# Attention over sequences taken two at a time in a fused transformer block: keys of a pair in one product, the 257th keys in the opening

## The chip, the cores and the metric

The kernel runs on one core of a Trainium2 chip. The metric is the device time of one execution in microseconds. The kernel before was timed in three runs. Besides the times there is one execution taken by the hardware profiler; all rows below are from it, with times counted from the start of its span. TensorE multiplies matrices (a product loads a 128x128 stationary operand and streams up to 512 moving columns into a bank of PSUM), VectorE, ScalarE and GpSimd do the rest, and SyncE issues most DMAs. The engines run their own instruction streams and meet at semaphores.

## The reference

One block of a transformer over 32 sequences of 32 tokens, width 512. The part that the change touches is the first sublayer, a cross attention of 16 heads of 32, in which each sequence attends to 257 keys of its own context; scores, softmax and mix are per sequence and head.

```
Q = split_heads(layernorm(x) @ W_q + b_q)     # 32 x 32 tokens, all at once
K = split_heads(ctx @ W_k + b_k)              # per sequence: 257 keys
V = split_heads(ctx @ W_v + b_v)
scores = Q K^T / sqrt(32), masked over the keys
x = x + (softmax(scores) V) @ W_o + b_o
x = x + retention(layernorm(x))               # not touched by the change
x = x + ffn(layernorm(x))                     # weights rounded to -1, 0, 1 by their mean magnitude
```

All of it is float32. The kernel keeps that precision by splitting each operand of a large product in a high and a low part (type float32r) and summing three products: high by high, high by low, low by high.

## The kernel before

**Opening.** The tokens are normalised and transposed (`turn_x`), the queries of all sequences projected (`project_queries` 0 to 7, twelve products of 512 columns each), the three weight matrices split in high and low parts (ScalarE writes the high, VectorE the low), and the values of all 257th keys are projected at once in fp32 and kept in HBM. At the start TensorE multiplies the identity by itself for a while (`keep_running`).

**The attention stage** goes over the 32 sequences one at a time; TensorE, ScalarE, VectorE, GpSimd and SyncE each have a loop over them, and TensorE's and VectorE's loop bodies hold two sequences.

- SyncE loads a context, 514 KB, to `raw` (one buffer) once VectorE has split the one before, and the sequence's last value row to `v_last`.
- VectorE splits it (`split_context`: a cast of `raw` to the high part at L1194, a subtraction for the low part at L1196) into one of two buffers, a sequence ahead.
- TensorE (`sequence`, with `product` at L232) projects the keys: for each of four blocks of 128 output features twelve products of 258 moving columns (257 keys and one of padding), the weights stationary. Then it transposes the mix of two sequences back (L477), projects the first 128 values (twelve products of 512 columns, the context stationary), transposes the probabilities of the sequence before in eight pieces (`turn`, L455), projects the second 128 values, mixes the values of the sequence before (`mix`, L469), and multiplies queries and keys (`score`, L446).
- ScalarE keeps each block of keys with its bias (`keep_keys`, L806) and of values (L816), takes the exponentials (L811), and keeps the turned probabilities (L821). In the order before, the exponentials of a sequence stand two ahead of the first block of keys of the next and two behind it.
- VectorE masks the scores as soon as they are there (`mask_scores`, L1242), takes the reciprocal of the sums (L1248), keeps the finished output of two sequences back (`keep_output`, L1272), splits the next context, weighs the last value (L1256), and adds and scales the mix (`keep_mixed`). `mix` on TensorE waits for `OT_kept`, the semaphore of `keep_output`, since both use bank 3.
- GpSimd copies the queries of a sequence (`pick_queries`, L1042) once the scores of two sequences back are done. Between these copies it prepares the feed-forward weights, which are loaded in sixteen chunks: for the first eight ScalarE sums the magnitudes (`sum_magnitudes`, L842; one ahead of each of sequences 2 to 9) and GpSimd loads the next chunk once a sum is done (`pass_chunk`); then GpSimd reduces the sums over the partitions (`scale_weights`); and for chunks 8 to 15 it rounds in three steps (`quantise_chunk`: L1080, L1082, the queries of the next sequence in between, L1085).

**After it** come the output projection, the retention sublayer and the feed-forward sublayer. Their weights are loaded towards the end of the attention stage: the output weight follows the last loads of SyncE, and ScalarE and VectorE split it ahead of, and during, the last sequence.

Of the kernel before, what the change touches and what calls it, by code (L numbers as in the profile page):

```python
# [31 lines left out]
P = 128  # L32
B, S, D = 32, 32, 512
KEYS = 257
KPAD = KEYS + 1
# [16 lines left out]
def build_block(nc, x, ctx_t, last_t, mask, ident, decay,  # L52
                w_xq, w_xk, w_xv, w_xo, w_q, w_k, w_v, w_g, w_o, w_1, w_2,
                b_xq, b_xk, b_xv, b_xo, b_g, b_o, gamma, beta, b_1, b_2, last_values, out):
    with ExitStack() as stack:
# [63 lines left out]
        at = R + 24768  # L119
        vals = sb("vals", [2, 2, D], F32, at)  # L120
# [4 lines left out]
        assert at + 22 * K + 4 * KEYS <= R + 48 * K  # L125
# [5 lines left out]
        raw = sb("raw", [C, KPAD], F32, at + 6208)  # L131
# [43 lines left out]
        last_projected, last_kept, last_stored = sem("last_projected"), sem("last_kept"), sem("last_stored")  # L175
        q_projected, q_kept = sem("q_projected"), sem("q_kept")
# [81 lines left out]

        O_BANK = (0, 1, 7)
# [9 lines left out]
        def _(sp):  # L269
# [22 lines left out]
            sp.wait_ge(inputs_set, 2)  # L292
            sp.dma_start(raw[:, :, 0:KEYS], ctx_t[:, :, 0, :].rearrange("c p k -> p c k")).then_inc(context_landed, 16)
# [10 lines left out]
            load_last(0, 0)  # L304

            def load(b, par):
                sp.wait_ge(context_split, b)
                sp.dma_start(raw[:, :, 0:KEYS],
                             ctx_t[:, :, bass.ds(b, 1), :].rearrange("c p b k -> p c (b k)")).then_inc(context_landed, 16)
                if later(b - 1):  # L310
                    sp.wait_ge(last_weighed, b - 1)
                load_last(b, par)

            load(1, 1)
            with sp.Fori(1, B // 2) as i:
                load(2 * i, 0)
                load(2 * i + 1, 1)
            sp.wait_ge(ffn_step, 24)
# [44 lines left out]
        def _(pe):  # L363
# [52 lines left out]
            project_queries(6)  # L416
            project_queries(7)
            pe.wait_ge(weights_low, 3)

            def project_keys(b, par):  # L420
                pe.wait_ge(context_split, b + 1)
                for m in range(C):
                    if m == 0 and later(b):
                        pe.wait_ge(keys_kept, 4 * b)
                    if m in (1, 2) and later(b):
                        pe.wait_ge(values_kept, 2 * b - 2 + m)
                    if m == 3:
                        pe.wait_ge(keys_kept, 4 * b + 1)
                    product(pe, bank[m % 3][:, 0:KPAD], lambda i, c: wk[i][:, c, m * P:(m + 1) * P],
                            lambda j, c: ctxs[par][j][:, c, :]).then_inc(keys_projected, 1)  # L430

            def project_values(b, par, half):
                pe.wait_ge(keys_kept, 4 * b + 2 + half)
                product(pe, bank[1 + half][:, :], lambda i, c: ctxs[par][i][:, c, half * P:(half + 1) * P],
                        lambda j, c: wv[j][:, c, :]).then_inc(values_projected, 1)

            def score_inputs(b):
                pe.wait_ge(queries_picked, b + 1)
                pe.wait_ge(keys_kept, 4 * b + 4)

            def score(b, par):

                for g in range(C):
                    for r in range(HG):
                        rows, place = slice(DH * r, DH * (r + 1)), (r + g) % HG
                        last = pe.matmul(bank[4 + g][S * place:S * (place + 1), 0:KEYS], qs[par][rows, g, :],  # L446
                                         kT[rows, g, :], start=True, stop=True)
                    last.then_inc(scores_ready, 1)
# [30 lines left out]
            def sequence(b, par):  # L479

                project_keys(b, par)
                if later(b - 1):
                    turn_mixed(b - 2)
                project_values(b, par, 0)
                if later(b):
                    turn(b - 1)
                project_values(b, par, 1)
                score_inputs(b)
                if later(b):
                    mix(b - 1, 1 - par)  # L490
                score(b, par)

            sequence(0, 0)
            sequence(1, 1)
            with pe.Fori(1, B // 2) as i:
                sequence(2 * i, 0)
                sequence(2 * i + 1, 1)
# [257 lines left out]
        def _(act):  # L755
# [48 lines left out]
            def keep_keys(b, m):  # L804
                act.wait_ge(keys_projected, 4 * b + m + 1)
                act.activation(kT[:, m, :], bank[m % 3][:, 0:KEYS], ACT.Identity,  # L806
# [7 lines left out]
            def keep_values(b, par, half):  # L814
                act.wait_ge(values_projected, 2 * b + half + 1)
                act.activation(vals[:, par, half, :], bank[1 + half][:, :], ACT.Copy).then_inc(values_kept, 1)  # L816
# [6 lines left out]
            def sequence(b, par):  # L823
                if later(b):
                    exponentiate(b - 1, 0)
                    exponentiate(b - 1, 1)
                keep_keys(b, 0)
                if later(b):
                    exponentiate(b - 1, 2)
                    exponentiate(b - 1, 3)  # L830
                for m in range(1, C):
                    keep_keys(b, m)
                keep_values(b, par, 0)
                if later(b):
                    keep_turned(b - 1)
                keep_values(b, par, 1)
# [8 lines left out]
            sequence(0, 0)  # L845
            sequence(1, 1)
            with act.Fori(1, C + 1) as i:
                sum_magnitudes(2 * i - 2, 0)
                sequence(2 * i, 0)
                sum_magnitudes(2 * i - 1, 1)  # L850
                sequence(2 * i + 1, 1)
            with act.Fori(C + 1, B // 2 - 1) as i:
                sequence(2 * i, 0)
                sequence(2 * i + 1, 1)
            sequence(B - 2, 0)
            act.wait_ge(queries_picked, B)
            split_weight(3)
            sequence(B - 1, 1)
# [17 lines left out]
            act.wait_ge(keys_projected, C * B)  # L876
# [140 lines left out]
        def _(pool):  # L1017
# [18 lines left out]
            pool.wait_ge(q_kept, 2 * C)  # L1036

            def pick_queries(b, par, half):
# [58 lines left out]
            pool.wait_ge(last_projected, 1)  # L1097
# [61 lines left out]
        def _(dve):  # L1159
# [29 lines left out]
            def split_context(b, par):  # L1189
                dve.wait_ge(context_landed, 16 * b + 16)  # L1190
                if later(b - 1):
                    dve.wait_ge(values_projected, 2 * (b - 1))
                high, low = ctxs[par]
                dve.tensor_copy(high[:, :, :], raw[:, :, :]).then_inc(context_high, 1)  # L1194
                dve.wait_ge(context_high, b + 1)
                dve.tensor_tensor(low[:, :, :], raw[:, :, :], high[:, :, :].bitcast(F32),  # L1196
                                  ALU.subtract).then_inc(context_split, 1)
# [442 lines left out]
```

## Time and profile before

| | |
|---|---|
| timed runs | 737.45, 738.5, 739.69 us; median 738.5 |
| span of the profiled execution | 735.1 us, granted clock 1.000 throughout |
| around the span | 3.4 us, by the median; the profiled execution has no time of its own beside its span |
| TensorE busy | 714.3 us, 97% of the span |
| VectorE, ScalarE, GpSimd busy | 396.5, 322.7, 221.8 us (54, 44, 30%) |
| key products, 128x258, three kinds of 512 each | 147.5, 144.5, 144.1 us busy |
| value products, 128x512, three kinds of 256 each | 106.0, 101.2, 100.8 us busy |
| attention stage | first key product at 43.3 us, last scores end at about 486.5 us |

Busy times of matmuls count the whole length of each record. Records of neighbouring products overlap, as the next starts while the last rows of the one before drain; what a product costs is the distance between two starts. A line of a timeline gives the start in us, the length, the engine, the line of the kernel, the operation with what it writes and reads, and how many equal ones were merged; in square brackets stands how long the engine had been idle and for whom it waited.

### The profile page before, as it was taken

The page shows a single profiled execution, that of the slowest core. Times are in us where ns is not written, and L with a number is a line of the kernel's source. Part 1 is how long each engine was busy: PE and PEld are TensorE (multiplying, and loading weights), DVE is VectorE, ACT ScalarE, POOL GpSimd, SP SyncE. Part 2 cuts the span into 40 slices and gives each one's busy share as a digit, 9 for nine tenths or more (in the row PEclk, how much of TensorE's full clock was granted, in tenths as well). Part 3 has the DMA queues.
Part 4 walks back from the last instruction along what each step waited for, and adds up shares of the span by engine and source line. Part 5 has one row for each costly group of instructions (what it writes and reads, how often), then busy time and mean ns, then how long its engine had stood idle before and what let it go on. Part 6 is the DMA issues. An engine that isn't in the chain of part 4 may idle for free.

```text
span 735.1 us, 18604 instructions
## 1 busy us (share of the span) xinstructions
PE 714.3 (97%) x7411; PEld 582.7 (79%) x7426; DVE 396.5 (54%) x1084; ACT 322.7 (44%) x697; POOL 221.8 (30%) x175
## 2 busy tenths in 40 slices
PE   7999999999999999999999999999998999999987
PEld 7788888888888888888888888877776667766743
DVE  5623323323675355255253233258577988897886
ACT  4425456455444444444443443555225424423434
POOL 1150001000996656655540000001323242233120
PEclk9999999999999999999999999999999999999999
DMA  7215332432123222222112112435001022102301
GB/s 258 93 33 188 137 117 98 143 110 101 32 93 118 89 90 63 90 79 67 40 35 62 32 33 63 168 123 206 38 1 30 8 51 50 31 19 50 45 1 43
DMA packets 49352, 57.48 MB, mean 78 GB/s; under 512 B 17808, under 2 KB 38544, under 8 KB 48048
## 3 DMA queue, kind: packets, MB, share of 16 engines
q1 hardware_dynamic: 45328, 40.25, 18.1%
q0 software_dynamic: 3328, 16.78, 6.3%
q8 instruction: 15, 0.25, 0.1%
q10 hardware_dynamic: 672, 0.13, 0.1%
q14 instruction: 9, 0.07, 0.0%
HBM read 51.19 MB, written 2.16 MB: 73 GB/s over the span
## 4 chain that ended last, share of the span: by engine, by line
PE 84%; DVE 6%; issue 5%; ACT 2%; POOL 2%; DMA 1%; SPq 0%; DVEq 0%; ACTq 0%; POOLq 0%
PE bank L232 64%; PE bank L455 4%; PE bank L616 3%; PE bank L469 3%; PE bank L446 3%; PE bank L655 2%; POOL X L1094 1%; PE bank L392 1%; PE bank L576 1%; PE bank L563 1%; DMA stage<-in_w_xo 1%; PE bank L551 1%; DVE s_sb L1421 1%; DVE h_max L1428 1%; DVE h_sb L1405 1%
## 5 line engine op out<-in xcount | busy, mean ns | idle before, releaser
L232 PE MATMUL bank<-ctx_high,wk_high 128*128 128x258 f32 x512 | 147.5, 288 | 0.6 <-DVE ctx_low L1196 0.5
L232 PE MATMUL bank<-ctx_low,wk_high 128*128 128x258 f32 x512 | 144.5, 282 | 0.0
L232 PE MATMUL bank<-ctx_high,wk_low 128*128 128x258 f32 x512 | 144.1, 281 | 0.0
L232 PEld LDWEIGHTS bank<-ctx_high,wk_high 128*128 128x128 f32 x512 | 96.7, 189 | 14.3 <-issue 13.0
L232 PE MATMUL bank<-wv_high,ctx_high 128*128 128x512 f32 x256 | 106.0, 414 | 0.0
L816 ACT ACTIVATE vals<-bank 128x512 f32<-128x512 f32 x64 | 38.2, 597 | 144.3 <-PE bank L232 144.3
L232 PE MATMUL bank<-wv_low,ctx_high 128*128 128x512 f32 x256 | 101.2, 395 | 0.0
L232 PE MATMUL bank<-wv_high,ctx_low 128*128 128x512 f32 x256 | 100.8, 394 | 0.0
L232 PEld LDWEIGHTS bank<-ctx_low,wk_high 128*128 128x128 f32 x512 | 96.7, 189 | 0.0
L232 PEld LDWEIGHTS bank<-ctx_high,wk_low 128*128 128x128 f32 x512 | 96.4, 188 | 0.0
L806 ACT ACTIVATE kT<-bank,bxk 128x257 f32<-128x257 f32 x128 | 59.9, 470 | 57.0 <-PE bank L232 56.9
L811 ACT ACTIVATE probs<-probs,nmax 128x257 f32<-128x257 f32 x128 | 63.8, 501 | 35.1 <-DVE nmax L1242 35.1
L1262 DVE TENSOR_TENSOR o_sb<-last_part,bank 128x128 f32<-128x128 f32 x32 | 9.2, 288 | 117.2 <-PE bank L469 117.2
L1042 POOL COPY qs<-qT 128x128 f32<-128x128 f32 (+1 forms) x32 | 9.9, 312 | 161.1 <-PE bank L446 141.9
L1082 POOL TENSOR_SCALAR stage<-stage 128x2048 f32<-128x2048 f32 x8 | 57.1, 7139 | 0.7
L232 PEld LDWEIGHTS bank<-wv_high,ctx_low 128*128 128x128 f32 x256 | 48.1, 188 | 11.3
L232 PEld LDWEIGHTS bank<-wv_high,ctx_high 128*128 128x128 f32 x256 | 48.2, 188 | 8.5
L232 PEld LDWEIGHTS bank<-wv_low,ctx_high 128*128 128x128 f32 x256 | 48.3, 188 | 8.4
L1194 DVE CAST ctx_high<-raw 128x1032 fp32r<-128x1032 f32 x32 | 46.2, 1445 | 15.3 <-POOL X L1094 10.1
L1272 DVE TENSOR_TENSOR OT<-bank,bxv 128x128 f32 (+1 forms) x32 | 9.3, 292 | 77.4 <-PE bank L477 77.2
L1242 DVE CUSTOM_DVE_ANT_0 probs<-bank,mbias 128x257 f32<-128x257 f32 x128 | 47.6, 422 | 0.0
L1053 POOL DMA_DIRECT2D stage<-in_w x16 | 13.2, 823 | 107.3 <-ACT stage L842 105.5
(218 smaller groups left out, 1408.2 us busy)
## 6 DMA issues: line engine op xcount, KB each, us to landing
raw<-in_ctx_t SPq DMA_DIRECT2D x32, 514.0 KB, 4.0
stage<-in_w POOLq DMA_DIRECT2D x16, 1024.0 KB, 5.9
X<-in_x SPq DMA_DIRECT2D x4, 512.0 KB, 4.2
v_last<-last_values SPq DMA_DIRECT2D x32, 64.0 KB
out<-X SPq DMA_DIRECT2D x8, 256.0 KB, 2.3
stage<-in_w_xv SPq DMA_DIRECT2D x1, 1024.0 KB, 7.6
stage<-in_w_xq SPq DMA_DIRECT2D x1, 1024.0 KB, 10.4
stage<-in_w_xk SPq DMA_DIRECT2D x1, 1024.0 KB, 5.4
```

Of the source, the lines that this page charges most:

```text
L232: last = pe.matmul(to, left(i, c), right(j, c), start=(c == 0 and i + j == 0), stop=(c == C - 1 and i == 1))
L446: last = pe.matmul(bank[4 + g][S * place:S * (place + 1), 0:KEYS], qs[par][rows, g, :], kT[rows, g, :], start=True, stop=True)
L455: last = pe.transpose(bank[4 + half][:, g * P:(g + 1) * P], probs[:, g, half * P:(half + 1) * P], idf[:, :])
L469: last = pe.matmul(bank[3][DH * j:DH * (j + 1), g * DH:(g + 1) * DH], pT[:, half, g, j * S:(j + 1) * S], vals[:, par, half, h * DH:(h + 1) ...
L616: last = pe.matmul(bank[UP_BANK[n]][:, :], yqT[:, c, :], w1q[:, c, n * 512:(n + 1) * 512], start=(c == 0), stop=(c == C - 1))
L655: last = pe.matmul(bank[to][:, :], hqT[:, f, :], w2q[:, f, :], start=(f == 0), stop=(f == FC - 1))
L806: act.activation(kT[:, m, :], bank[m % 3][:, 0:KEYS], ACT.Identity, bias=bxk[:, m:m + 1]).then_inc(keys_kept, 1)
L811: act.activation(probs[:, g, :], probs[:, g, :], ACT.Exp, bias=nmax[:, g:g + 1], scale=-1.0, accum_out=rowsum[:, g:g + 1]).then_inc(exps_r ...
L816: act.activation(vals[:, par, half, :], bank[1 + half][:, :], ACT.Copy).then_inc(values_kept, 1)
L1082: pool.tensor_scalar(at, at, ROUND, 1.0, ALU.subtract, ALU.min).then_inc(ffn_step, 1)
L1194: dve.tensor_copy(high[:, :, :], raw[:, :, :]).then_inc(context_high, 1)
L1242: dve.tensor_tensor_reduce(out=probs[:, g, :], in0=bank[4 + g][:, 0:KEYS], in1=mbias[:, :], scale=-SCALE, scalar=BIG, op0=ALU.add, op1=ALU ...
```

## The change

The sequences are taken in pairs. A context buffer holds two sequences, [C, 2, 256], and the keys of both are projected in one product of 2 x 256 = 512 moving columns; a pair has four blocks of keys where two sequences had eight. The padding column is gone. The 257th keys of all 32 sequences are projected in the opening, in fp32 with the same unsplit weights and last context rows that are in SBUF anyway (`project_last_keys`, between queries 6 and 7), kept with their bias by VectorE (`lastK`), and copied into place by GpSimd ahead of each sequence's queries. The score products are the same.

TensorE's order in a pair is: keys 0 and 1, turned mix and turned probabilities of the earlier sequences, keys 2 and 3, first values, mix and scores; values 2 and 3, turned mix and probabilities, the last values, mix and scores. The values go through the banks 1, 2, 0, 1. ScalarE takes all four exponentials together, behind the first values (even sequences) or at the start of the next pair (odd ones), and the sums of magnitudes stand behind the turned probabilities. On VectorE `split_context` works two sequences ahead and stands ahead of `keep_output`. SyncE issues the last values one sequence later than the context. The core of the diff:

```
-        ctxs = [pair("ctx0", [C, KPAD], R), pair("ctx1", [C, KPAD], R + 8256)]
-        kT = sb("kT", [C, KEYS], F32, R + 16512)
+        pair_shape = [C, 2, KEYS_MOST]
+        ctxs = [[sb("ctx0_high", pair_shape, F32R, U + 40 * K), sb("ctx0_low", pair_shape, F32R, U + 56 * K)],
+                pair("ctx1", pair_shape, R)]
+        kT = sb("kT", [C, 2, KEYS], F32, R + 16 * K)
...
+            def project_last_keys():
+                staged_ready(pe, 2)
+                pe.wait_ge(last_kept, 2 * C - 1)
+                for m in range(C):
+                    for c in range(C):
+                        last = pe.matmul(bank[3][:, m * B:(m + 1) * B], stage[0][:, c, m * P:(m + 1) * P], lastT[:, c, :],
+                                         start=(c == 0), stop=(c == C - 1))
+                last.then_inc(last_projected, 1)
...
+            def project_keys(i, par, m):
+                if m == 0:
+                    pe.wait_ge(context_split, 2 * i + 2)
+                if m < 2 and later(i):
+                    pe.wait_ge(values_kept, 4 * i - 1 + m)
+                if m == 3:
+                    pe.wait_ge(keys_kept, 4 * i + 1)
+                product(pe, bank[m % 3][:, :], lambda h, c: wk[h][:, c, m * P:(m + 1) * P],
+                        lambda h, c: ctxs[par][h][:, c, :, :].rearrange("p b k -> p (b k)")).then_inc(keys_projected, 1)
...
+            def sequences(i, par):
+                b = 2 * i
+                project_keys(i, par, 0)
+                project_keys(i, par, 1)
+                if later(i):
+                    turn_mixed(b - 2)
+                    turn(b - 1)
+                project_keys(i, par, 2)
+                project_keys(i, par, 3)
+                project_values(i, par, 0, 0)
+                score_inputs(i, 0)
+                if later(i):
+                    mix(b - 1, 1)
+                score(b, 0)
+                project_values(i, par, 0, 1)
+                project_values(i, par, 1, 0)
+                if later(i):
+                    turn_mixed(b - 1)
+                turn(b)
+                project_values(i, par, 1, 1)
+                score_inputs(i, 1)
+                mix(b, 0)
+                score(b + 1, 1)
...
+            def sequences(i, between=nothing, after=nothing):      # ScalarE
+                b = 2 * i
+                if later(i):
+                    for g in range(C):
+                        exponentiate(b - 1, g)
+                keep_keys(i, 0)
+                keep_keys(i, 1)
+                if later(i):
+                    keep_turned(b - 1)
+                between()
+                keep_keys(i, 2)
+                keep_keys(i, 3)
+                keep_values(i, 0, 0)
+                for g in range(C):
+                    exponentiate(b, g)
+                keep_values(i, 0, 1)
+                keep_values(i, 1, 0)
+                keep_turned(b)
+                after()
+                keep_values(i, 1, 1)
...
+                sequences(i, lambda: sum_magnitudes(2 * i - 2, 0), lambda: sum_magnitudes(2 * i - 1, 1))
...
+            sequences(PAIRS - 1, split_output_weight)
...
+                pool.tensor_copy(kT[:, :, par, KEYS_MOST:KEYS], lastK[:, :, bass.ds(b, 1)]).then_inc(last_keys_placed, 1)
                 pool.tensor_copy(qs[par][:, :, :],
                                  qT[half][:, :, bass.ds(b * S - 512 * half, S)]).then_inc(queries_picked, 1)
...
+            split_context(0, 0, 0)
+            split_context(1, 0, 1)
+            dve.wait_ge(last_projected, 2)
             dve.wait_ge(q_projected, 2 * C)
+            dve.tensor_tensor(lastK[:, :, :], bank[3][:, 0:C * B].rearrange("p (m b) -> p m b", m=C),
+                              bxk[:, :].unsqueeze(2).broadcast_to([P, C, B]), ALU.add).then_inc(last_keys_kept, 1)
...
                     invert_sums(b - 1)
+                if more:
+                    split_context(b + 2, 1 - context, par)
+                if weights:
+                    split_weight(3)
                 if later(b - 1):
                     keep_output(b - 2)
-                if more:
-                    split_context(b + 1, 1 - par)
-                else:
-                    split_weight(3)
```

## Rows read from the trace of the kernel before

**Rows 1.** The page, the chain that ended last, shares of the span by engine.
```profile
PE 84%; DVE 6%; issue 5%; ACT 2%; POOL 2%; DMA 1%; SPq 0%; DVEq 0%; ACTq 0%; POOLq 0%
```

**Rows 2.** The chain in order of time, 428 to 475: start, length, piece.
```profile
430.66 5.97 PE bank L232 x48
...
453.36 0.87 PE bank L455 x8
454.23 2.79 PE bank L232 x12
...
458.36 6.00 PE bank L232 x48
...
467.90 5.57 DMA stage<-in_w_xo
...
473.54 1.92 ACT wxo_high L761
```

**Rows 3.** Timeline of TensorE, 444 to 459, keys and first values.
```profile
444.68 0.28 PE L232 MATMUL bank<-ctx_low,wk_high 128*128 128x258 f32 x1
...
450.28 0.27 PE L477 MATMUL bank<-idf,o_sb 128*128 128x128 f32 x1
...
450.63 0.39 PE L232 MATMUL bank<-wv_low,ctx_high 128*128 128x512 f32 x1
...
452.96 0.40 PE L232 MATMUL bank<-wv_high,ctx_low 128*128 128x512 f32 x1
```

**Rows 4.** Timeline of TensorE, 0 to 60, identity and query products.
```profile
13.61 1.95 PE L392 MATMUL bank<-idf 128*128 128x128 f32 x16
...
29.89 0.39 PE L232 MATMUL bank<-xT_low,wxq_high 128*128 128x512 f32 x1
...
43.27 0.28 PE L232 MATMUL bank<-ctx_high,wk_high 128*128 128x258 f32 x1
```

**Rows 5.** Timeline of VectorE, 14 to 70, the first context.
```profile
37.32 0.69 DVE L1194 CAST ctx_high<-raw 128x1032 fp32r<-128x1032 f32 x1
38.05 1.23 DVE L1196 TENSOR_TENSOR ctx_low<-raw,ctx_high 128x1032 fp32r<-128x1032 f32 x1
```

**Rows 6.** The page, DMA issues: count, KB each, us to landing.
```profile
raw<-in_ctx_t SPq DMA_DIRECT2D x32, 514.0 KB, 4.0
```

**Rows 7.** Timeline of GpSimd, 60 to 190, from the eighth sum to rounding.
```profile
168.20 0.55 POOL L1053 DMA_DIRECT2D stage<-in_w  x1 [13.02 <-ACT stage L842]
...
185.86 0.29 POOL L1042 COPY qs<-qT 128x128 f32<-128x128 f32 x1
```

**Rows 8.** Timeline of all engines, 300 to 322, one rounded chunk.
```profile
304.95 0.71 PE L446 MATMUL bank<-kT,qs 32*32 32x257 f32 x32
...
305.97 0.28 POOL L1042 COPY qs<-qT 128x128 f32<-128x128 f32 x1 [6.65 <-PE bank L446]
...
306.25 1.99 POOL L1080 TENSOR_SCALAR stage<-stage,w_inv 128x2048 f32<-128x2048 f32 x1
...
308.32 7.10 POOL L1082 TENSOR_SCALAR stage<-stage 128x2048 f32<-128x2048 f32 x1
...
308.81 0.18 DVE L1248 RECIPROCAL rrow<-rowsum 128x4 f32<-128x4 f32 x1 [1.56 <-ACT probs L811]
...
312.07 3.90 DVE L1194 CAST ctx_high<-raw 128x1032 fp32r<-128x1032 f32 x1
```

**Rows 9.** The page, costliest groups, the key evictions: busy, mean ns, idle before.
```profile
L806 ACT ACTIVATE kT<-bank,bxk 128x257 f32<-128x257 f32 x128 | 59.9, 470 | 57.0 <-PE bank L232 56.9
```

**Rows 10.** Timelines of VectorE and GpSimd, 186 to 195, the first rounded chunk.
```profile
187.06 1.73 DVE L1194 CAST ctx_high<-raw 128x1032 fp32r<-128x1032 f32 x1
188.33 7.43 POOL L1082 TENSOR_SCALAR stage<-stage 128x2048 f32<-128x2048 f32 x1
188.83 5.42 DVE L1196 TENSOR_TENSOR ctx_low<-raw,ctx_high 128x1032 fp32r<-128x1032 f32 x1
```

More of the change, by code:

```diff
@@ L416, in _ @@
             project_queries(6)
+            project_last_keys()
             project_queries(7)
             pe.wait_ge(weights_low, 3)
[L420 to L430, printed above, removed]
@@ new lines, in project_values, with score_inputs @@
+            def project_values(i, par, which, half):
+                n = 2 * which + half
+                if n < 3:
+                    pe.wait_ge(keys_kept, 4 * i + 2 + n)
+                else:
+                    pe.wait_ge(values_kept, 4 * i + 1)
+                product(pe, bank[VALUES_BANK[n]][:, :], lambda h, c: ctxs[par][h][:, c, which, half * P:(half + 1) * P],
+                        lambda h, c: wv[h][:, c, :]).then_inc(values_projected, 1)
+            def score_inputs(i, which):
+                pe.wait_ge(last_keys_placed, 2 * i + which + 1)
+                pe.wait_ge(queries_picked, 2 * i + which + 1)
+                pe.wait_ge(keys_kept, 4 * i + 4)
@@ L446, in score @@
                         last = pe.matmul(bank[4 + g][S * place:S * (place + 1), 0:KEYS], qs[par][rows, g, :],
-                                         kT[rows, g, :], start=True, stop=True)
+                                         kT[rows, g, par, :], start=True, stop=True)
                     last.then_inc(scores_ready, 1)
@@ L821, in keep_turned, with nothing @@
                     act.activation(pT[:, half, :, :], bank[4 + half][:, :].rearrange("p (g n) -> p g n", g=C), ACT.Copy).then_inc(probs_kept, 1)
[L823 to L834, printed above, removed]
-                    keep_turned(b - 1)
-                keep_values(b, par, 1)
+            def nothing():
+                pass
+            def sequences(i, between=nothing, after=nothing):
[6 more added lines that the diff above has]
+                if later(i):
+                    keep_turned(b - 1)
+                between()
[9 more added lines that the diff above has]
+                keep_values(i, 1, 1)
             def sum_magnitudes(n, k):
@@ L1273, in keep_output, with sequence @@
                                   bxv[:, :].unsqueeze(2).broadcast_to([P, HG, S]), ALU.add).then_inc(OT_kept, 1)
-            def sequence(b, par, nth, more=True):
+            def sequence(b, par, context, nth, more=True, weights=False):
                 if later(b):
@@ L1290, in sequence, with sequences @@
                     keep_mixed(b - 1)
-            sequence(0, 0, 0)
-            sequence(1, 1, 0)
-            with dve.Fori(1, B // 2 - 1) as i:
-                sequence(2 * i, 0, i)
-                sequence(2 * i + 1, 1, i)
-            sequence(B - 2, 0, B // 2 - 1)
-            sequence(B - 1, 1, B // 2 - 1, more=False)
+            def sequences(i, context, nth, more=True):
+                sequence(2 * i, 0, context, nth, more)
+                sequence(2 * i + 1, 1, context, nth, more, weights=not more)
+            sequences(0, 0, 0)
+            sequences(1, 1, 1)
+            with dve.Fori(1, PAIRS // 2 - 1) as i:
+                sequences(2 * i, 0, 2 * i)
+                sequences(2 * i + 1, 1, 2 * i + 1)
+            sequences(PAIRS - 2, 0, PAIRS - 2)
+            sequences(PAIRS - 1, 1, PAIRS - 1, more=False)
             def tile(t):
```

120 lines of the change are left out of this document (52 added, 68 removed).

## The prediction

> **What bounds the kernel now.** I read the chain that ended last first. TensorE holds 84% of it [rows 1], so what is off TensorE costs only where TensorE waits for it. Then the chain in order of time: the attention stage is one unbroken run of TensorE pieces, and two sequences take 458.36 - 430.66 = 27.70 us, 13.85 each [rows 2]. Third, the single matmuls: with 258 moving columns they start (450.28 - 444.68)/47 = 0.1191 us apart, with 512 columns (452.96 - 450.63)/10 = 0.2330 us [rows 3]. The durations in the records (0.28 and 0.39) overlap and are no cost; the distance of two starts is. A sequence is 48 x 0.1191 + 24 x 0.2330 = 11.31 us of projections and 2.54 us of the rest: the eight transposes, 0.87 [rows 2]; the transpose of the mix, 450.63 - 450.28 - 0.23 = 0.12 [rows 3]; mix and scores, 458.36 - 454.23 - 2.79 = 1.34 [rows 2]; the remainder are restarts. Last I read VectorE and GpSimd, since the change moves what TensorE waits for onto them.
>
> The sum stands against the profiled execution, 735.1 us of span; the median of the timed runs is 738.5, so 3.4 us lie around the span, and I carry them over.
>
> **Keys of a pair.** 96 products become 48 of 512 columns. Before: 96 x 0.1191 = 11.43 us for two sequences. After, bounds from the nearest rows: 48 x 0.2330 = 11.18 as the values in the same stage, or 48 x 0.2268 = 10.89 as the queries' products of the opening, (43.27 - 29.89)/59 [rows 4]. I take the middle, 11.03: saved 0.40 a pair (0.25 to 0.54). The transpose of the mix now stands directly ahead of the eight transposes, so of its 0.12 up to all goes; I take 0.09, twice a pair, bounds 0 and 0.12. Together 0.58 a pair (0.25 to 0.78), 16 pairs: **-9.3 us (-12.5 to -4.0)**. The evictions on ScalarE, the split's missing 257th column and one more tiny copy on GpSimd lie beside these products and cost nothing by themselves.
>
> **The 257th keys.** 16 fp32 matmuls, each recorded twice as the identity products are (8 of them stand as x16 [rows 4]), so 32 records in TensorE's opening. Upper bound: 1.95/16 = 0.122 us a record at 128 columns, 3.9 us; lower: a quarter of it for 32 columns, 1.0. I take **+2.6**, nearer the upper end, as the stationary side stays 128x128. TensorE runs without a gap there, so it is all on the path. The first key product now also waits for a second context: the first is split at 38.05 + 1.23 = 39.3 [rows 5], the load then takes about 4.0 [rows 6], the split 1.9, so 45.3, and TensorE comes at 43.3 + 2.6 = 45.9. Hidden with 0.6 us to spare; at the lower bound of the 2.6 the wait takes its place.
>
> **The sums of the feed-forward weights.** The eighth sum moves on ScalarE from ahead of sequence 9 to behind the turned probabilities of sequence 8, about 25 us into pair 4. GpSimd was released by it at 168.20 and came to the queries of sequence 10 at 185.86, 17.7 us later [rows 7]. By the lengths above, TensorE wanted these at 43.3 + 10 x 13.85 + 12.4 = 194.2 (12.4 is a sequence less mix and scores), a slack of 8 us. After: pair 4 starts at 45.9 + 25.7 + 3 x 27.1 = 152.9 (the first pair has no earlier sequence to turn and mix), the sum is done at 178.7, 10.8 later, while TensorE comes to these scores only 0.9 later. The slack turns into a wait of **+1.8** (0 to 3).
>
> **The order on VectorE.** `keep_output` now stands behind `split_context`, and the mix waits for it (`OT_kept`). So the mix of an even sequence waits for the split that VectorE does in the second half of the pair, and that split meets GpSimd's rounding of the weights, which is released by the same scores. Count from the start s of an even sequence's scores. Before, the first rounding step started at s + 1.30, the second at s + 3.37 and ran 7.10 [rows 8]. After, a copy of four elements a partition stands ahead, between nothing and the 0.28 of the queries' copy, say 0.15: second step at s + 3.5. The reciprocal came at s + 3.86; with the key eviction of 0.47 [rows 9] gone from between the exponentials, s + 3.39, and the cast of the split 0.10 to 0.22 behind it: s + 3.5 to 3.6. TensorE wants the mix at s + 0.67 + 36 x 0.2330 + 0.87 + 0.2 = s + 10.1. Which of the two comes first decides. The cast first: rows 10 show it, 187.06 to 188.79, let in when the first step ended; the second step went on to 7.43 and the subtraction beside it took 5.42 instead of 1.23. Then the split ends at s + 9.7, the output is kept at s + 10.0, TensorE waits for nothing. The second step first: the cast started at 312.07 during it and ended at 315.97, 0.55 behind it [rows 8]; then the split ends at s + 12.4, the output is kept at 12.7, TensorE waits 2.6. It happens once in each of pairs 6 to 11, where GpSimd has caught up: 0 or 15.6 us. I take the cast first, **0**: in the one case where the two stood this near, it got in.
>
> The page "SBUF — State Buffer" of the Trainium skill, section "SBUF: two separate sides", says that such a VectorE operation and a GpSimd one lock each other out for a whole instruction, and counts a subtraction of two SBUF operands among them. The cast's 3.90 agrees; the subtraction's 5.42 does not, as it ended at 194.25, 1.5 us ahead of the GpSimd step that ran beside it [rows 10].
>
> The first rounded chunk is another matter: GpSimd comes late there (above) and starts it as it hands over the queries of sequence 10, 0.8 us ahead of the scores, so its second step covers s + 1.2 to 8.3. The cast must wait to s + 8.9, and the subtraction runs beside the third step, 1.23 to 5.42: the output is kept at s + 10.4 to 14.6, a wait of 0.3 to 4.5 once. I take **+3.0**.
>
> **The end.** ScalarE takes the output weight's high half ahead of keys 2 and 3 of the last pair. Its load is issued behind the weighing of sequence 29, about 7 us into the pair, and lands 5.6 later; with 1.92 for the half [rows 2] and two evictions the keys are kept at 15.9 us, where TensorE wants them at 15.1. Some of this it waited before as well: **+0.5** (0 to 1).
>
> **Sum.** -9.3 + 2.6 + 1.8 + 0 + 3.0 + 0.5 = -1.4: span 733.7, time **737 us**, no change that can be told. A measurement of this kernel can tell about 0.3%, 2.2 us. The forecast's own range, from the bounds: best -12.5 + 1.0 + 0 + 0.3 + 0, worst -4.0 + 3.9 + 3 + 4.5 + 1, which would not all meet: 731 to 743.
>
> **Rivals.** First, **slower**: GpSimd's second step gets ahead of the cast in pairs 6 to 11. Place: TensorE idle ahead of the mix of each even sequence there; price 6 x 2.6 = 15.6, time 752.7; it decides when the cast comes later than about s + 3.5. For it: the register work ahead of the cast in a loop, and a copy that may be shorter than 0.15. Against it: rows 10. Second, **clearly faster**: the key products run at 0.2268, GpSimd is ready for sequence 10, and the first chunk's subtraction is hardly slowed: -12.5 + 2.6 + 0.3 + 0.5, about -9, time 729.4; for it speaks that the queries' products ran at that distance for 59 starts. Third, the subtraction cannot run beside the second step at all. Then the split ends behind that step whichever comes first: s + 11 + 1.2, kept at 12.5, a wait of 2.4 six times, time 751.5. It is the section cited above that would have it so; rows 10 speak against it. That the change doesn't do what it says, the wide products no cheaper per column: without the -6.4 of that term, about 743.
>
> **Chances.** Forecast 0.49, of it 0.22 faster by over 0.3%, 0.21 within, 0.06 slower. Clearly faster 0.14. GpSimd first 0.29 (if only some of the six pairs, between the two), the subtraction shut out 0.05, no gain per column 0.03: all slower. So 0.36 faster, 0.21 within, 0.43 slower. The range must reach both signs: 729.5 to 753; 731 to 743 is the likeliest case's own.
>
> **What would show it.** Key products with 512 columns 0.227 to 0.233 us apart; a pair in 27.1 us outside the rounding (pairs 1 to 3 and 12 to 14); first key product at 45 to 47 us; an idle TensorE of 1 to 3 us ahead of the mix in pair 5, and one ahead of the next. In pairs 6 to 11: a cast of about 0.7 and a subtraction of 5.4 say cast first; a cast of about 7 us and 2.6 us idle ahead of the even mix say the rival. The forecast is wrong if a quiet pair takes over 27.5 us, if the pairs 6 to 11 show that idle time, or if a wait stands where none is named here, as in the split ahead of a pair's first key.

## The result and the profile after

763.7 us (four runs, 762.7 to 763.8) against 738.0 of the kernel before: a ratio of 1.0345, interval 1.0328 to 1.0362. The forecast was 737, no change that can be told; the time also lies beyond the upper end of the range, 753. The profiled execution took 763.8 us; its span of 761.7 is 26.6 more than the span before.

The page after, against [rows 1]: busy time, the chain that ended last by engine, and the group of VectorE's cast.

```profile
PE 718.0 (94%) x6690; PEld 552.9 (73%) x6690; DVE 438.3 (58%) x1084; ACT 312.4 (41%) x633; POOL 224.0 (29%) x207
...
PE 72%; DVE 15%; issue 6%; ACT 3%; DMA 3%; POOL 0%; DVEq 0%; SPq 0%; ACTq 0%; POOLq 0%
...
L1247 DVE CAST ctx_high<-raw 128x1024 fp32r<-128x1024 f32 x32 | 90.0, 2812 | 26.7 <-DMA raw<-in_ctx_t 16.4
```

TensorE fell from 97% of the span to 94% and from 84% of the chain to 72%, and VectorE rose from 6% to 15%. The cast of a context takes 2.8 us on average, where undisturbed it takes 0.7 (a row in experiment e8 below). What TensorE waited for stands in its table of waits (us in total, times, longest):

```profile
PE bank L500 <- DVE OT L1326: 20.2, 7, 6.7
...
PE bank L500 <- POOL qs L1094: 3.3, 1, 3.3
```

TensorE waited 20.2 us ahead of a mix (L500), for the output that VectorE keeps (L1326), and once 3.3 for the queries of sequence 10.

**A pair without rounding** became faster. Timeline of TensorE, the scores of three sequences (L477) and two key products:

```profile
87.34 0.72 PE L477 MATMUL bank<-kT,qs 32*32 32x257 f32 x32
...
98.08 0.72 PE L477 MATMUL bank<-kT,qs 32*32 32x257 f32 x32
...
101.60 0.39 PE L238 MATMUL bank<-ctx_high,wk_high 128*128 128x512 f32 x1
...
104.09 0.39 PE L238 MATMUL bank<-ctx_high,wk_low 128*128 128x512 f32 x1
...
114.26 0.72 PE L477 MATMUL bank<-kT,qs 32*32 32x257 f32 x32
```

The two key products are eleven starts apart, so (104.09 - 101.60)/11 = 0.2264 us each. They come late in a run of such products: the eleven starts before them, from 99.06 on, are 0.231 apart, about as those of the short run in [rows 3]. The even half, from the even scores to the odd ones, is 10.74 us long, the odd half, from there to the next even ones, 16.18, together 26.92, where [rows 2] have 27.70. Where a single pair has a number below, it is counted from the odd scores of the pair before to its own odd scores.

**A pair with rounding** lost more than that. Timeline of the even half of pair 8: VectorE and GpSimd from its scores on, then TensorE; to be read against [rows 8].

```profile
298.29 0.18 DVE L1302 RECIPROCAL rrow<-rowsum 128x4 f32<-128x4 f32 x1 [1.09 <-ACT probs L853]
298.47 7.57 DVE L1247 CAST ctx_high<-raw 128x1024 fp32r<-128x1024 f32 x1
306.08 1.23 DVE L1249 TENSOR_TENSOR ctx_low<-raw,ctx_high 128x1024 fp32r<-128x1024 f32 x1
307.22 0.28 DVE L1326 TENSOR_TENSOR OT<-bank,bxv 128x128 f32 x1
...
295.93 0.18 POOL L1093 COPY kT<-lastK 128x4 f32<-128x4 f32 x1 [10.80 <-PE bank L477]
296.06 0.28 POOL L1094 COPY qs<-qT 128x128 f32<-128x128 f32 x1
296.33 1.99 POOL L1132 TENSOR_SCALAR stage<-stage,w_inv 128x2048 f32<-128x2048 f32 x1
298.40 7.10 POOL L1134 TENSOR_SCALAR stage<-stage 128x2048 f32<-128x2048 f32 x1
...
294.91 0.72 PE L477 MATMUL bank<-kT,qs 32*32 32x257 f32 x32
...
307.65 0.75 PE L500 MATMUL bank<-vals,pT 128*32 128x32 f32 x64 [2.63 <-DVE OT L1326]
308.34 1.16 PE L477 MATMUL bank<-kT,qs 32*32 32x257 f32 x32
```

GpSimd's second rounding step starts at 298.40, the cast at 298.47: 0.07 us late. The cast lasts until 306.04, 0.54 behind the end of that step, the output is kept at 307.5, and TensorE has stood idle for 2.63. The scores behind the wait take 1.16 us instead of 0.72. The table by stretches of the same pair (us, busy us of each engine, then the granted clock) shows why:

```profile
300.00:308.40 8.40, 5.77 (x101) 4.68 (x105) 7.68 (x5) 2.23 (x4) 5.50 (x1) 1.00 0.00 0
308.40:311.00 2.60, 2.60 (x37) 1.50 (x37) 2.08 (x15) 1.12 (x5) 1.21 (x3) 0.51 0.34 63
311.00:315.00 4.00, 4.00 (x18) 3.25 (x17) 2.15 (x2) 1.65 (x5) 4.00 (x1) 0.89 0.31 107
```

After the idle time the granted clock is 0.51, the level of 1.2 GHz, and comes back within some 4 us. The odd halves that follow the waits of pairs 7 to 11 take 17.1 to 17.8 us instead of 16.18. The page "TensorE: Matmul & The Clock Gate" of the Trainium skill, section "What's actually happening", calls the throttled clock the default state that activity releases; the rows agree so far as the 0.51 stands behind the idle time.

**The other terms.** The chain in the opening (start us, us), the records behind it, and last the timeline of pair 5:

```profile
30.00 10.43 PE bank L238 x46
40.43 3.49 PE bank L410 x32
43.92 16.45 PE bank L238 x72
```

All records of the 257th keys, and those of the identity in the kernel before (lengths in ns, least, median and most; first and last start):

```profile
L410 PE MATMUL bank<-lastT,stage x32: 190/276/276, 40.3 to 43.6; 128*128 128x32 f32 x32
...
L392 PE MATMUL bank<-idf x62: 275/275/582, 3.6 to 15.3; 128*128 128x128 f32 x62
```

```profile
178.43 0.55 POOL L1105 DMA_DIRECT2D stage<-in_w  x1 [15.18 <-ACT stage L895]
...
187.82 0.41 POOL L1119 PARTITION_ALL_REDUCE w_total<-w_both  x1 [8.34 <-issue]
195.76 0.26 POOL L1120 TENSOR_SCALAR w_scale<-w_total 128x2 f32<-128x2 f32 x1 [7.54 <-issue]
...
197.06 0.29 POOL L1094 COPY qs<-qT 128x128 f32<-128x128 f32 x1
...
197.78 0.75 PE L500 MATMUL bank<-vals,pT 128*32 128x32 f32 x64 [3.31 <-POOL qs L1094]
...
200.06 0.63 PE L238 MATMUL bank<-wv_high,ctx_low 128*128 128x512 f32 x1
200.49 0.63 PE L238 MATMUL bank<-wv_high,ctx_high 128*128 128x512 f32 x1
```

The 257th keys hold TensorE for 3.5 us; their 32 records fill 3.65 in the timeline, of which 0.28 are the last one's own length. The second context is split at 45.1 us, the first key product starts at 46.6 and waits for nothing. In pair 5 ScalarE's last sum releases GpSimd at 178.43, the queries are ready at 197.35, and TensorE has waited 3.31. The products behind that wait are 0.43 us apart, again the lower clock; that, and no late output, is what lengthens this even half to 12.34 us.

**Where the 26.6 us are.** To the second scores +2.0; from there to the last scores +24.1 (440.9 against 416.8); behind them +0.5, which I have not traced. The fifteen pairs between would be 15 x 26.92 = 403.8 us undisturbed, 13.0 less than before. On top stand 37.1: 20.2 of waits ahead of the mix, 3.4 for the sums, 1.3 at the end, and 12.2 by difference, which is about the share of the slow clock (1.6 in pair 5, 2.8 behind the wait of pair 6, 1.3 to 1.6 behind each of those of pairs 7 to 11).

### The profile page after: what moved, and what is told of

It is laid out like the page before. It is cut to its first block, busy times and chain, and to the rows that moved or that the text cites. A ratio compares the mean times of both kernels' runs of the same rounds, so it can differ in the third digit from the quotient of the medians.

```text
span 761.7 us, 16948 instructions
## 1 busy us (share of the span) xinstructions
PE 718.0 (94%) x6690; PEld 552.9 (73%) x6690; DVE 438.3 (58%) x1084; ACT 312.4 (41%) x633; POOL 224.0 (29%) x207
## 4 chain that ended last, share of the span: by engine, by line
PE 72%; DVE 15%; issue 6%; ACT 3%; DMA 3%; POOL 0%; DVEq 0%; SPq 0%; ACTq 0%; POOLq 0%
PE bank L238 53%; DVE ctx_high L1247 8%; PE bank L658 3%; PE bank L500 3%; PE bank L486 2%; PE bank L477 2%; PE bank L697 2%; ACT probs L853 1%; DMA raw<-in_ctx_t 1%; DVE last_part L1310 1%; PE bank L618 1%; PE bank L417 1%; DMA stage<-in_w_xo 1%; PE bank L605 1%; PE bank L593 1%
## 5 line engine op out<-in xcount | busy, mean ns | idle before, releaser
L238 PE MATMUL bank<-ctx_high,wk_high 128*128 128x512 f32 x256 | 105.9, 414 | 0.0
L1247 DVE CAST ctx_high<-raw 128x1024 fp32r<-128x1024 f32 x32 | 90.0, 2812 | 26.7 <-DMA raw<-in_ctx_t 16.4
L238 PE MATMUL bank<-ctx_low,wk_high 128*128 128x512 f32 x256 | 102.2, 399 | 0.0
L238 PE MATMUL bank<-ctx_high,wk_low 128*128 128x512 f32 x256 | 101.7, 397 | 0.0
L848 ACT ACTIVATE kT<-bank,bxk 128x512 f32<-128x512 f32 x64 | 44.1, 690 | 97.4 <-PE bank L238 97.4
L238 PEld LDWEIGHTS bank<-ctx_high,wk_high 128*128 128x128 f32 x256 | 49.9, 195 | 18.0 <-issue 8.4
L238 PEld LDWEIGHTS bank<-ctx_high,wk_low 128*128 128x128 f32 x256 | 49.6, 194 | 11.0
L238 PEld LDWEIGHTS bank<-ctx_low,wk_high 128*128 128x128 f32 x256 | 49.9, 195 | 9.4
L500 PE MATMUL bank<-vals,pT 128*32 128x32 f32 x2048 | 25.5, 203 | 24.7 <-DVE OT L1326 20.2
L500 PEld LDWEIGHTS bank<-vals,pT 128*32 128x32 f32 x2048 | 22.1, 115 | 36.4 <-issue 36.4
```

The lines of the kernel that those rows point to most:

```text
L238: last = pe.matmul(to, left(i, c), right(j, c), start=(c == 0 and i + j == 0), stop=(c == C - 1 and i == 1))
L500: last = pe.matmul(bank[3][DH * j:DH * (j + 1), g * DH:(g + 1) * DH], pT[:, half, g, j * S:(j + 1) * S], vals[:, par, half, h * DH:(h + 1) ...
L848: act.activation(kT[:, m, :, 0:KEYS_MOST], bank[m % 3][:, :].rearrange("p (b k) -> p b k", b=2), ACT.Identity, bias=bxk[:, m:m + 1]).then_ ...
L1247: dve.tensor_copy(high, raw[:, :, :]).then_inc(context_high, 1)
```

## The experiments

Theory: in pairs 6 to 11 the order decides in which cast and second step reach SBUF, the memory that both work on, and the rest of the loss hangs on the idle time that follows. Rivals: the subtraction cannot run beside the step at all; the context lands too late; rounding beside the split costs TensorE its time wherever it stands. Where there is no interval, a time is that of one run; the kernel before took 738.6 beside e1 to e4 and 737.2 (median of seven) beside e5 to e8. Single runs also differ by up to 4.5 us where no edit touches them: the first scores of e3 stand at 64.4 us instead of 60.3 (granted clock 0.86 from 45.4 to 64.4), and behind the last scores e4 takes 254.4 us instead of 249.9 (clock 0.99). So the argument goes by pairs, not by totals.

**e1: GpSimd's steps a little later.**

```
+                for k in range(3):
+                    pool.tensor_copy(spare[:, k, :], minus_half[:, 0:4])
                 pool.tensor_scalar(at, at, w_inv[...], ROUND, ALU.mult, ALU.add)
```

> The changed kernel, with three more tiny copies on GpSimd (four elements a partition into an unused vector) ahead of the first rounding step of each chunk, so that its second step starts about 0.4 us later against the scores of the even sequence. Order theory (whichever of the second rounding step and VectorE's cast gets the shared port first decides, and in the changed kernel the cast came 0.07 us too late): in pairs 7 to 11 the cast takes about 0.7 instead of 7.6 us, the subtraction about 5.4 beside the step, the mix of the even sequence waits under 0.3 instead of 2.6, and a pair takes 26.9 to 27.4 us instead of 31.2; the chunks of pairs 5 and 6, which start late, stay as they are. Time about 740. Shut-out theory (a VectorE subtraction of two operands in SBUF cannot run beside the step at all): the cast is short, the subtraction ends only behind the step, and the wait stays at 2 us or more, a pair above 30.5, time about 760. Late-context theory (the split is late because its context lands late): nothing changes, 762 to 765.

741.7 us: more work on GpSimd, and 22 us less. Timeline of one even half:

```profile
291.09 0.76 DVE L1250 CAST ctx_high<-raw 128x1024 fp32r<-128x1024 f32 x1
291.89 5.40 DVE L1252 TENSOR_TENSOR ctx_low<-raw,ctx_high 128x1024 fp32r<-128x1024 f32 x1
297.21 0.28 DVE L1329 TENSOR_TENSOR OT<-bank,bxv 128x128 f32 x1
...
291.40 7.40 POOL L1137 TENSOR_SCALAR stage<-stage 128x2048 f32<-128x2048 f32 x1
```

The cast is 0.31 us ahead and gets in, the subtraction runs beside the step and ends 1.5 us before it, the mix waits for nothing, and pairs 8 to 11 take 27.0 us; pair 7 takes 28.4, behind a wait in pair 6. For pairs 7 to 11 the order theory holds; the rival of a late context falls there, and so does that of a subtraction that is shut out. Pair 6 is different. Its cast and its mix in the same run, on VectorE and TensorE:

```profile
235.69 0.69 DVE L1250 CAST ctx_high<-raw 128x1024 fp32r<-128x1024 f32 x1 [1.77 <-DMA raw<-in_ctx_t]
...
242.17 0.79 PE L501 MATMUL bank<-vals,pT 128*32 128x32 f32 x64 [4.16 <-DVE OT L1329]
```

There too the cast gets in, and the mix still waits 4.16 us, since the context had landed late. So by this run the late context accounts for some 4 of the 6.73 in pair 6, and the order for the rest.

For the subtraction the page "SBUF — State Buffer" of the Trainium skill, section "SBUF: two separate sides", would have the opposite; the measurement decides, 5.40 us within the 7.40 of the step.

**e8: one such copy instead of three**, the loop above with `range(1)`, to see how sharp the order is.

> The kernel after with one needless copy of four elements a partition on GpSimd ahead of each first rounding step, where the earlier run had three. In the trace of the kernel after step two starts at 298.40 and the cast at 298.47, 0.07 us too late; one such copy took 0.13 to 0.18 us. Order theory with nothing but who comes first: the cast is then 0.06 to 0.11 us ahead and gets in, in most of the pairs 7 to 11 (27.0 us a pair), time 741 to 747 us. Rival, that the cast needs a real lead of some 0.2 us or more, or that GpSimd has the first say when both ask: pairs 7 to 11 stay at 31 to 32 us, time 762 to 765 us.

743.5 us. Timeline, the rows of two pairs; the first two in pair 6, the others in pair 8:

```profile
235.81 7.62 DVE L1250 CAST ctx_high<-raw 128x1024 fp32r<-128x1024 f32 x1 [1.69 <-DMA raw<-in_ctx_t]
...
235.79 7.09 POOL L1137 TENSOR_SCALAR stage<-stage 128x2048 f32<-128x2048 f32 x1
...
294.87 0.69 DVE L1250 CAST ctx_high<-raw 128x1024 fp32r<-128x1024 f32 x1
295.60 5.41 DVE L1252 TENSOR_TENSOR ctx_low<-raw,ctx_high 128x1024 fp32r<-128x1024 f32 x1
...
294.92 7.59 POOL L1137 TENSOR_SCALAR stage<-stage 128x2048 f32<-128x2048 f32 x1
```

0.02 us behind the step the cast is shut out for all of it, 0.05 ahead it passes, and the step is the one that is longer, by 0.5. So it went in each of pairs 7 to 11 (ahead by 0.05 to 0.12), all of which now have an even half of 10.7 to 10.8. A lead of 0.05 us was enough.

**e2: the first two steps cut to 4 of 2048 columns**.

```
-                pool.tensor_scalar(at, at, ...)
+                part = at[:, 0:4]
+                pool.tensor_scalar(part, part, ...)
```

> The changed kernel with the first two rounding steps of each chunk cut to four columns, so that the rounded weights are not the reference's; the third step and all loads stay. If GpSimd's steps are the whole cause in pairs 6 to 11 (order theory, and shut-out theory as well): these pairs take 26.9 to 27.2 us, as the quiet ones, and the time falls by 23 to 28 to 736 to 741, while the wait of about 3 us ahead of the mix in pair 5 stays, as it comes from the sums. Late-context theory: pairs of over 30 us stay.

731.3 us, lower than expected, since pairs 5 and 6 lose their collisions as well: all pairs from 6 on take 26.9, but for the last with 28.2. Left, beside the end, is the wait for the sums, in the table of waits of TensorE:

```profile
PE bank L500 <- POOL qs L1094: 3.0, 1, 3.0
```

Behind this wait the clock stayed at 1.00 (192 to 205 us) and the even half at 10.89, where in the kernel after 3.31 us cost another 1.6. Idle time of this length may or may not cost the clock.

**e3: the output kept ahead of the split**, VectorE's order of before, with all else as after.

```
+                if later(b - 1):
+                    keep_output(b - 2)
                 if more:
                     split_context(b + 2, 1 - context, par)
-                if later(b - 1):
-                    keep_output(b - 2)
```

> The changed kernel with VectorE's order of before: the output of two sequences back is kept ahead of the split instead of behind it. Order theory: the mix no longer hangs on the split, so the wait of 2.6 us ahead of the even mix in pairs 7 to 11 goes; the cast is still shut out to the end of the second step, the split ends about 12.4 us behind the even scores, and TensorE wants both contexts of the next pair about 11.4 behind them, so a wait of about 1 us appears ahead of a pair's first key product. Pair 28 to 29 us, time about 748 to 752. If the mix waits for something else than the kept output, the wait stays and the time stays above 760.

754.8 us, 4.1 of them in the opening as said above. Pairs 6 to 11 have an even half of 10.7 to 10.8, and the odd halves behind them take 18.2, once 19.9. Timeline of TensorE in one of them:

```profile
306.27 0.49 PE L238 MATMUL bank<-ctx_high,wk_high 128*128 128x512 f32 x1 [1.07 <-DVE ctx_low L1249]
...
312.79 1.09 PE L486 MATMUL bank<-idf,probs 128*128 128x128 f32 x8 [0.69 <-ACT probs L853]
```

The late split now meets the next key product, 1.07, and TensorE waits a second time, 0.69, for the probabilities, whose masking stands behind the split on VectorE. The clock stayed at 1.00 in this pair. The place in the order chooses who waits; the split is late either way.

**e4: twelve products of the identity ahead of each even mix**, so that TensorE is not idle there.

```
+                for n in range(12):
+                    pe.matmul(bank[6][:, 0:P], idf[:, :], idf[:, :], start=True, stop=True)
```

> The changed kernel with twelve products of the identity with itself (about 2.6 us of work that nobody uses) on TensorE ahead of the mix of each even sequence, in all pairs. It asks for the cause of the 1.6 us a pair that the changed kernel loses beside its wait of 2.6. Clock theory (the granted clock was 0.51 in the 2.6 us behind the wait and 1.00 ahead of it; TensorE is slowed because it had stood idle): the wait is filled, the clock stays at 1.00, the pairs 7 to 11 take 26.9 + 2.6 = 29.5, which is less than the 31.2 without the useless work; the quiet pairs also take 29.5; time about 763.7 + 8 x 2.6 - 6 x 1.7 = 774 (770 to 778). Rival (the 1.6 us are another wait, of the second half of the pair, as for a late context): the pairs 7 to 11 stay at 31 or above.

781.4 us, above the expected 770 to 778; 4.5 of it stand behind the last scores, where the edit changes nothing. Every quiet pair pays the full 2.65 (29.57 us), as expected. In pairs 8 to 11, where the products stand in the place of the wait, the even half is 13.4, as in the kernel after, but the odd half is back at 16.2 from up to 17.8. One stretch over such a pair, with the granted clock behind the engines' times:

```profile
303.00:321.00 18.00, 18.00 (x218) 14.86 (x215) 13.68 (x37) 7.69 (x22) 13.01 (x7) 1.00 0.12 33
```

So the up to 1.6 us a pair in the odd half belong to the clock after idling, not to a second collision.

**e5: the rounding moved by one sequence**: steps one and two behind the odd scores, step three behind the even ones.

```
+            pick_queries(10, 0, 0)
...
-                pick_queries(2 * n - 6, 0, half)
-                quantise_chunk(n, lambda: pick_queries(2 * n - 5, 1, half))
+                pick_queries(2 * n - 5, 1, (2 * n - 5) // 16)
+                quantise_chunk(n, lambda: pick_queries(2 * n - 4, 0, (2 * n - 4) // 16))
```

> GpSimd's rounding is moved by one sequence: steps one and two of a chunk are released by the scores of the odd sequence, step three by those of the even one; nothing else differs from the kernel after. Order theory (the even mix waits because step two, released by the even scores, is in SBUF 0.07 us ahead of the cast): step two now meets the split of the first half of a pair, whose mix of the odd scores comes late enough (a cast that is blocked ends about 11 us behind the scores, the mix of that half stands 15.8 us behind them); beside the split that counts runs only step three, the subtraction takes some 5.4 us at most and the output is kept about 8.8 us behind the even scores, TensorE wants it at 10.1. So no idle time ahead of the even mix, pairs 7 to 11 in 26.9 to 27.1 us where the kernel after has 31.0 to 32.0, pairs 5 and 6 shorter by some us, time 737 to 743 us. Rival, that the rounding costs TensorE its 4 us a pair wherever in the pair it stands (contention, not order): pairs 7 to 11 stay above 30 us, time about 760 us.

735.3 us, somewhat below the expected 737 to 743. Timeline:

```profile
295.80 6.90 DVE L1248 CAST ctx_high<-raw 128x1024 fp32r<-128x1024 f32 x1 [0.58 <-DMA raw<-in_ctx_t]
...
303.88 0.28 DVE L1327 TENSOR_TENSOR OT<-bank,bxv 128x128 f32 x1
...
295.06 7.10 POOL L1134 TENSOR_SCALAR stage<-stage 128x2048 f32<-128x2048 f32 x1
...
307.05 0.76 PE L500 MATMUL bank<-vals,pT 128*32 128x32 f32 x64
```

The cast is still shut out, 6.90 us, but in the half of the pair where the output is kept at 304.2 and the mix stands at 307.05: nobody waits. Pairs 7 to 11 take 26.92 us, pair 6 27.52, pair 5 still 31.69. The rival that rounding costs the same wherever it stands falls.

**e6: the sums half a pair earlier**, alone.

```
-            sequences(0)
-            with act.Fori(1, C + 1) as i:
-                sequences(i, lambda: sum_magnitudes(2 * i - 2, 0), lambda: sum_magnitudes(2 * i - 1, 1))
+            sequences(0, nothing, lambda: sum_magnitudes(0, 0))
+            with act.Fori(1, C) as i:
+                sequences(i, lambda: sum_magnitudes(2 * i - 1, 1), lambda: sum_magnitudes(2 * i, 0))
+            sequences(C, lambda: sum_magnitudes(2 * C - 1, 1))
```

> The sums of magnitudes alone are taken half a pair earlier on ScalarE (the eighth between keys 1 and 2 of pair 4 instead of behind the turned probabilities). Theory: the scores of sequence 10 wait about 3 us for GpSimd because the last sum is late; with it about 13 us earlier GpSimd is ready some 10 us before TensorE wants the queries of sequence 10, the distance of the scores of sequences 9 and 10 falls from 19.5 to about 16.2 us, and pairs 7 to 11 keep their 31 to 32 us: 758 to 761 us, a little more or less as the first two rounded chunks come to stand elsewhere. Rival, that it is GpSimd's own chain (reduction over the partitions, scale) that is late whenever it is released: the distance stays at 18 us or more, time 763 to 764 us.

754.7 us, lower than expected. The scores of sequences 9 and 10 are 16.18 us apart: that wait is gone, and GpSimd has the queries at 178.97, well before TensorE wants them. With it went the clock after it (pair 5 takes 27.84 instead of 31.89), and the chunks that had run into each other in pair 6 came apart (29.79 instead of 34.35). Pairs 7 to 11 keep their 30.8 to 32.1. In the table of waits of TensorE the longest is 2.7 now, no more 6.7:

```profile
PE bank L500 <- DVE OT L1327: 16.8, 7, 2.7
```

**e7: both, and the load of the output weight issued one step earlier on SyncE.**

```
-            sp.wait_ge(last_weighed, B - 2)
-            load_last(B - 1, 1)
             ...
+            sp.wait_ge(last_weighed, B - 2)
+            load_last(B - 1, 1)
```

> The rounding moved by one sequence, the sums half a pair earlier, and the load of the output weight issued ahead of the last sequence's last value row on SyncE. If the waits are what they were read to be, they all go: every pair from 1 to 15 in 26.9 to 27.2 us, nothing left of the slower key order but the gain of 0.78 us a pair less the 3.5 us of the 257th keys: by the kernel without the first two rounding steps (731.3) less about 3 us for the sums and 1.2 at the end 727 us, 725 to 730, faster than the kernel before by 1.2 to 1.8%. Rival, that the queries and rounding on GpSimd are too much for a pair once the waits are gone, or that the load on SyncE delays a context: one or two us in each of pairs 5 to 11, 735 to 741 us, no gain over the kernel before.

727.9 us (four runs, 726.5 to 728.3): 0.9865 of the kernel before, interval 0.9843 to 0.9887. All pairs from 2 to 15 take 26.9 to 27.0 us, the last 26.92 (28.35 in e5). The table by stretches over the attention stage, TensorE's busy time first and the granted clock behind the engines:

```profile
...
200.00:345.00 145.00, 145.00 (x1671) 115.69 (x1670) 99.17 (x231) 61.08 (x153) 86.27 (x46) 1.00 0.27 88
345.00:476.00 131.00, 131.00 (x1517) 104.68 (x1515) 60.29 (x192) 56.38 (x134) 29.62 (x21) 1.00 0.23 73
```

From 200 to 476 us TensorE is never idle. The wide key products were worth having; what the change lost, it lost by where two other engines' work came to stand. This is the version that beats both kernels. How much of its last pair is due to the load alone was not tried by itself.

## Why the prediction was wrong

The step that failed is "I take the cast first, 0", in the part on the order on VectorE. It rested on a copy of an estimated 0.15 us and on a cast 0.10 to 0.22 us behind the reciprocal: two sums, each of several rows, that came out at the same instant, s + 3.5. Counted from the scores at 294.91, the step came at s + 3.49 and the cast at s + 3.56. Both estimates were right to 0.05 us; the difference between them, 0.07, was below what the rows could tell, and [rows 10], where the cast had got in, said nothing on who comes first here. An even chance for each would have been the honest reading. The rival "slower", with 0.29, named the place and the price of the wait, 2.6 (2.63 measured).

The rival's 752.7 was itself too low by 11 us. Its price had no term for the clock that falls behind an idle time of 2.6 us, 1.3 to 1.6 more a pair, and it took six equal pairs, where pair 6 had 6.73: the chunk before, late itself, shut out the cast at 217.41 for 7.53 us, so the next context was loaded late, and its cast at 234.99 came 0.08 us behind the next second step. Even with that cast in first the wait was 4.16 (e1), a cost of a late context that the prediction named nowhere. The pairs' larger gain, 13.0 us over fifteen instead of 15 x 0.58 = 8.7, hid part of this.

The terms of the sum, one by one:

| | forecast | measured |
|---|---|---|
| keys and transposed mix, a pair | -0.58 (-0.78 to -0.25) | -0.78: the bounds' better end; distance 0.2264 late in a run, the queries' rather than the values' of [rows 3, 4] |
| 257th keys | +2.6 (1.0 to 3.9) | +3.5: 0.109 us from start to start, the identity's distance and not a quarter of it |
| second context | hidden | hidden |
| sums | +1.8 (0 to 3) | +3.3, and 1.6 of clock behind it |
| order of cast and step | 0, rival 15.6 | 20.2 of waits, and most of 12.2 by the clock |
| first chunk | +3.0 | no wait ahead of the even mix of pair 5: output kept at s + 10.3, TensorE at the lower clock there at s + 11.7; 6.73 in pair 6 |
| end | +0.5 (0 to 1) | +1.3 |

For the 257th keys the 1.95/16 = 0.122 us of the prediction holds the last record's own length; from start to start the identity products stand (1.95 - 0.28)/15 = 0.111 apart, so the upper bound should have been 3.6, and the 32 columns, at (3.65 - 0.28)/31 = 0.109, came out at it. For the sums the mechanism was right and the size was not: GpSimd took 18.6 us from the last sum to the queries (178.43 to 197.06) instead of 17.7 [rows 7], and TensorE came at 194.5 instead of 195.1, as the pairs ahead are shorter than I took them. At the end the load lands at 497.0 and the half of the weight takes 1.92 more, as counted; the two key evictions behind it and the restart make the rest. That the subtraction runs beside the second step, against the cited page, was right (e1). Clearly faster, the second rival, was what the change could give: e7 took 727.9, against 729.4 worked out there, though not by the change alone.

## What to carry to other kernels

Where two estimated starts decide who gets a shared resource and they lie within the error of the estimate, take both outcomes as equally likely, and look for an order in which the loser has time to spare: here one tiny copy took the loss from 3.5% to 0.9%, and a shift of the rounding by half a pair took it to about the time of the kernel before (735.3, one run, against 737.2). The gain of 1.35% came only with the sums and the load moved as well (e7). An edit that shortens the bounding engine's work also brings its demands forward, so each producer that was ready with a few microseconds to spare needs its slack counted again, with its work moved earlier in the same edit. Price an idle time of TensorE with what it may cost the clock behind it, not with its length alone.

## What the runs showed of the hardware

- The cast and a GpSimd step of 2048 columns exclude each other as wholes, and who comes first is decided within hundredths of a microsecond: at 0.02 us late it waited out 7.1 us, at 0.05 early it ran in 0.69 (e8). That agrees with the page "SBUF — State Buffer" of the Trainium skill, section "SBUF: two separate sides", by which whoever starts first has the port for the whole instruction.
- Idle times of 2.6 to 3.3 us lowered the granted clock to 0.50 or 0.51 behind them in the kernel after; 3.0 us in e2 did not. Useless products in the idle time kept it at 1.00 (e4).
- fp32 products of 32 moving columns with a 128x128 stationary side stood 0.109 us from start to start, a record, those of 128 columns 0.111 [rows 4]: a quarter of the columns saved next to nothing.
